# Moments of the first layer's norms: from VectorE's aggregates to GpSimd arithmetic over four tiles

**Profile.** One profiled execution on the slowest core, in us unless ns is written; L12 is line 12 of the kernel. 1 busy time (PEld: TensorE's weight loads), 2 busy tenths in 40 slices (PEclk: granted clock), 3 DMA queues, 4 the chain that ended last, 5 costly groups with the idle time before them and its releaser, 6 DMA issues. The chain is left out here.

```text
span 4060.8 us, 52981 instructions
## 1 busy us (share of the span) xinstructions
PE 3569.2 (88%) x12520; PEld 1269.3 (31%) x12520; DVE 3308.2 (81%) x5083; ACT 2381.5 (59%) x3655; POOL 2394.2 (59%) x1611
## 2 busy tenths in 40 slices
PE   6788888888788888888887899999999969999998
PEld 2222222222222222222222333333333324444444
DVE  6999999999999899999993588888888846566565
ACT  4767666766667567766662467766767723333333
POOL 3887888878888788878882122222222235444444
PEclk8999989888889889998897899999999979999999
DMA  4111211021111121011111212112112123222331
GB/s 152 63 48 47 67 65 63 32 68 63 63 50 44 68 68 63 29 65 63 64 56 51 71 60 62 46 51 63 46 51 63 51 70 116 90 89 90 102 119 53
DMA packets 146862, 268.71 MB, mean 66 GB/s; under 512 B 16550, under 2 KB 39966, under 8 KB 146238
## 3 DMA queue, kind: packets, MB, share of 16 engines
q1 hardware_dynamic: 146622, 266.59, 20.1%
HBM read 226.23 MB, written 38.34 MB: 65 GB/s over the span
## 5 line engine op out<-in xcount | busy, mean ns | idle before, releaser
L1093 POOL TENSOR_TENSOR state<-state,c_rep 128x1024 f32<-128x1024 f32 x512 | 1198.9, 2355 | 315.1 <-DVE state L939 299.2
L939 DVE TENSOR_TENSOR_SCAN state<-decay,p_drive 128x1024 f32<-128x1024 f32 x512 | 1170.8, 2287 | 60.0 <-DVE p_drive L931 17.3
L1829 DVE TENSOR_REDUCE row_max<-p_scores 128x1 f32<-128x512 f32 x1088 | 695.9, 682 | 202.7 <-PE p_scores L1544 177.6
L748 ACT ACTIVATE decay<-dt_rep,a_neg 128x511 f32<-128x511 f32 x1030 | 673.4, 712 | 83.7 <-DVE state L939 82.1
L1707 ACT ACTIVATE probs_T<-p_scores_T 128x512 f32<-128x512 f32 x1024 | 560.7, 597 | 252.5 <-PE p_scores_T L1568 232.2
L931 DVE TENSOR_TENSOR p_drive<-dtu_rep,p_b 128x1024 f32<-128x1024 f32 x512 | 627.6, 1226 | 62.7 <-issue 15.8
L492 PE MATMUL p_y<-state,w 128*32 128x512 f32 x2064 | 608.8, 672 | 43.0 <-DVE u L910 43.0
L2603 POOL TENSOR_TENSOR gated<-gated,route_rep 128x512 f32<-128x512 f32 x256 | 325.3, 1276 | 305.0 <-ACT gated L2345 298.5
L1544 PE MATMUL p_scores<-k_stack,q_stack 72*128 72x512 bf16 x1088 | 431.5, 401 | 32.5 <-DVE row_max L1829 24.2
L767 ACT ACTIVATE ffn_raw<-p_ffn,w 128x512 f32<-128x512 f32 x208 | 142.2, 684 | 518.2 <-PE p_ffn L552 249.7
L1568 PE MATMUL p_scores_T<-q_stack,k_stack 75*128 75x512 bf16 x1024 | 409.3, 400 | 14.9 <-ACT probs_T L1707 11.8
(11 more groups left out here) (231 smaller groups left out, 4563.0 us busy)
## 6 DMA issues: line engine op xcount, KB each, us to landing
route_rep<-route_scratch SPq DMA_DIRECT2D x256, 256.0 KB, 4.9
c_rep<-c_scratch SPq DMA_DIRECT2D x136, 256.0 KB, 3.1
dt_rep<-dt_scratch SPq DMA_DIRECT2D x130, 256.0 KB, 3.1
dtu_rep<-dt_scratch SPq DMA_DIRECT2D x130, 256.0 KB, 3.0
k_stack<-q_k_scratch SPq DMA_DIRECT2D x216, 96.0 KB
q_stack<-q_k_scratch SPq DMA_DIRECT2D x216, 96.0 KB
dt_scratch<-dt_dtu SPq DMA_DIRECT2D x34, 512.0 KB, 3.8
q_k_scratch<-q_k_parts SPq DMA_DIRECT2D x36, 384.0 KB, 2.9
```

What stands on the lines that cost most here:

```text
L748: nc.scalar.activation(dA[:, i % RA, 1:], dt_rep[:, k % 2, i % 2, 1:], ACT.Exp, scale=a_neg[:, i:i + 1]).then_inc(decayed.sem, 1)
L939: nc.vector.tensor_tensor_scan(flat(pair(hs, j)), flat(pair(dA, j)), flat(p_dr[:, :, :]), 0.0, ALU.mult, ALU.add).then_inc(scanned.sem, 1)
L1093: nc.gpsimd.tensor_tensor(pair(hs, j), pair(hs, j), crep[:, j % NG0, :].unsqueeze(1).broadcast_to([P, 2, T]), ALU.mult)\
L1829: nc.vector.tensor_reduce(mx[:, j, h:h + 1], p_s[i % 3][:, :], AX.X, ALU.max).then_inc(maxed.sem, 1)
```

**Starting point.**

| what | value |
|---|---|
| median of 3 runs | 4054.76 us (4050.65 to 4069.74) |
| the profiled execution's own time | 4062.62 us |
| its span | 4060.8 us |
| granted TensorE clock, mean share | 0.923 |
| VectorE busy, 115 to 2300 us (the first layer's loop, in the main) | 1949.30 of 2185 us |
| TensorE busy, the same stretch | 1833.52 us |
| GpSimd busy, the same stretch | 1714.39 us |
| ScalarE busy, the same stretch | 1403.21 us |

**Computes.**

```python
def _layernorm(x, axis=-1, eps=1e-05):
    m = jnp.mean(x, axis=axis, keepdims=True)
    v = jnp.var(x, axis=axis, keepdims=True)
    return (x - m) / jnp.sqrt(v + eps)

# _L0_attn_ref: rmsnorm, projection, causal convolution, silu, then
def step(h, inp):
    ut, dtt, Bt, Ct = inp
    dA = jnp.exp(dtt[..., None] * A)
    h = dA * h + dtt[..., None] * Bt[:, None, :] * ut[..., None]
    y = jnp.einsum('bdn,bn->bd', h, Ct)
    return (h, y)
...
x = x + _layernorm(_L0_attn_ref(_layernorm(x), ...))
x = x + _layernorm(_L0_ffn_ref(_layernorm(x), ...))
x = x + _layernorm(_L1_attn_ref(_layernorm(x), ...))
x = x + _layernorm(_L1_ffn_ref(_layernorm(x), ...))
```

**Change tried.** For each group of statistics VectorE issues its four BATCH_NORM_STATS as before (count, mean and count times variance of the even and of the odd elements), and the four BATCH_NORM_AGGREGATE behind them are gone, with the wait between the two. GpSimd combines the halves for the four tiles together: the sum and difference of the two means, the sum of the two spreads, the squared difference, the scalings. The variance is kept at four times its size until epsilon is added. The semaphores that VectorE signals for a group count one instead of two, those of GpSimd three more. The second layer's norms keep their aggregates.

```diff
@@ -152,7 +152,7 @@
     pick_b = sb_early("pick_b0", [P, NG0, P], BF16)
 
     st = sb("ln_stats", [P, 4, TJ, 6])
-    mv = sb("ln_mean_var", [P, 4, TJ, 2])
+    mean = sb("ln_mean", [P, 4, TJ])
     rs = sb("ln_rstd", [P, 4, TJ])
     nm = sb("ln_minus_mean", [P, 2, TJ])
     nb = sb("ln_bias", [P, 2, TJ])
...
@@ -856,11 +857,6 @@
             hold(dve)
             for j in range(TJ):
                 last = nc.vector.bn_stats(st[:, at, j, :], src(j))
-            last.then_inc(done.sem, 1)
-            dve.wait_ge(done.sem, done.at(s, 1))
-            hold(dve)
-            for j in range(TJ):
-                last = nc.vector.bn_aggr(mv[:, at, j, :], st[:, at, j, :])
             last.then_inc(done.sem, 1)
 
         def make_weights():
@@ -1018,29 +1014,45 @@
 
         def rstd(s, at, stats, var, to):
 
+
+            spread, total, twice = st[:, at, :, 0], st[:, at, :, 2], st[:, at, :, 3]
             pool.wait_ge(stats.sem, stats.at(s))
             hold(pool)
-            nc.gpsimd.tensor_scalar(to, mv[:, at, :, 1], LN_EPS, None, ALU.add).then_inc(var.sem, 1)
+            nc.gpsimd.tensor_tensor(spread, st[:, at, :, 1], st[:, at, :, 4], ALU.subtract)
+            nc.gpsimd.tensor_tensor(twice, st[:, at, :, 1], st[:, at, :, 4], ALU.add)
+            nc.gpsimd.tensor_tensor(total, total, st[:, at, :, 5], ALU.add).then_inc(var.sem, 1)
             pool.wait_ge(var.sem, var.at(s, 1))
+            hold(pool)
+            nc.gpsimd.tensor_tensor(spread, spread, spread, ALU.mult)
+            nc.gpsimd.tensor_scalar(total, total, 4.0 / D, None, ALU.mult).then_inc(var.sem, 1)
+            nc.gpsimd.tensor_scalar(mean[:, at, :], twice, 0.5, None, ALU.mult)
+            pool.wait_ge(var.sem, var.at(s, 2))
+            hold(pool)
+            nc.gpsimd.tensor_tensor(total, total, spread, ALU.add).then_inc(var.sem, 1)
+
+            pool.wait_ge(var.sem, var.at(s, MOMENTS))
+            hold(pool)
+            nc.gpsimd.tensor_scalar(to, total, 0.25, LN_EPS, ALU.mult, ALU.add).then_inc(var.sem, 1)
+            pool.wait_ge(var.sem, var.at(s, MOMENTS + 1))
             nc.gpsimd.tensor_tensor(to, to, half_neg[:, :], ALU.pow).then_inc(var.sem, 1)
 
         def a_scales(s, b):
 
 
-            r, v = rx[:, b, :], mv[:, 1, :, 1]
+            r, v = rx[:, b, :], st[:, 1, :, 2]
             pool.wait_ge(a_norm.sem, a_norm.at(s - 1))
             pool.wait_ge(h_norm.sem, h_norm.at(s - 2))
             rstd(s, 1, a_stats, a_var, r)
-            nc.gpsimd.tensor_scalar(nm[:, 0, :], mv[:, 1, :, 0], -1.0, None, ALU.mult).then_inc(a_var.sem, 1)
-            pool.wait_ge(a_var.sem, a_var.at(s, 3))
+            nc.gpsimd.tensor_scalar(nm[:, 0, :], mean[:, 1, :], -1.0, None, ALU.mult).then_inc(a_var.sem, 1)
+            pool.wait_ge(a_var.sem, a_var.at(s, MOMENTS + 3))
             nc.gpsimd.tensor_tensor(tmp[:, :], r, r, ALU.mult).then_inc(a_var.sem, 1)
             nc.gpsimd.tensor_tensor(bx[:, b, :], nm[:, 0, :], r, ALU.mult).then_inc(a_var.sem, 1)
-            pool.wait_ge(a_var.sem, a_var.at(s, 5))
+            pool.wait_ge(a_var.sem, a_var.at(s, MOMENTS + 5))
             nc.gpsimd.tensor_tensor(tmp[:, :], tmp[:, :], v, ALU.mult).then_inc(a_var.sem, 1)
-            pool.wait_ge(a_var.sem, a_var.at(s, 6))
+            pool.wait_ge(a_var.sem, a_var.at(s, MOMENTS + 6))
             hold(pool)
-            nc.gpsimd.tensor_scalar(tmp[:, :], tmp[:, :], RMS_EPS, None, ALU.add).then_inc(a_var.sem, 1)
-            pool.wait_ge(a_var.sem, a_var.at(s, 7))
+            nc.gpsimd.tensor_scalar(tmp[:, :], tmp[:, :], 0.25, RMS_EPS, ALU.mult, ALU.add).then_inc(a_var.sem, 1)
+            pool.wait_ge(a_var.sem, a_var.at(s, MOMENTS + 7))
             nc.gpsimd.tensor_tensor(tmp[:, :], tmp[:, :], half_neg[:, :], ALU.pow).then_inc(a_var.sem, 1)
             pool.wait_ge(a_var.sem, a_var.at(s))
             nc.gpsimd.tensor_tensor(s2[:, :], tmp[:, :], r, ALU.mult)
...
@@ -1101,10 +1113,10 @@
                 .then_inc(y_done.sem, 1)
 
         def normalize(s, t, at, var):
-            pool.wait_ge(var.sem, var.at(s, 2))
-            nc.gpsimd.tensor_tensor(t, t, mv[:, at, :, 0:1].broadcast_to([P, TJ, D]), ALU.subtract)\
+            pool.wait_ge(var.sem, var.at(s, MOMENTS + 2))
+            nc.gpsimd.tensor_tensor(t, t, mean[:, at, :].unsqueeze(2).broadcast_to([P, TJ, D]), ALU.subtract)\
                 .then_inc(var.sem, 1)
-            pool.wait_ge(var.sem, var.at(s, 3))
+            pool.wait_ge(var.sem, var.at(s, MOMENTS + 3))
             nc.gpsimd.tensor_tensor(t, t, rs[:, at, :].unsqueeze(2).broadcast_to([P, TJ, D]), ALU.mult)\
                 .then_inc(var.sem, 1)
@@ -1125,7 +1137,7 @@
         def f_scales(s):
             pool.wait_ge(f_norm.sem, f_norm.at(s - 1))
             rstd(s, 2, f_stats, f_var, rs[:, 2, :])
-            nc.gpsimd.tensor_scalar(nm[:, 1, :], mv[:, 2, :, 0], -1.0, None, ALU.mult).then_inc(f_var.sem, 1)
+            nc.gpsimd.tensor_scalar(nm[:, 1, :], mean[:, 2, :], -1.0, None, ALU.mult).then_inc(f_var.sem, 1)
             pool.wait_ge(f_var.sem, f_var.at(s))
             nc.gpsimd.tensor_tensor(nb[:, 1, :], nm[:, 1, :], rs[:, 2, :], ALU.mult).then_inc(f_rstd.sem, 1)
```

More of the change, by code:

```diff
@@ L199, in layer0 @@
     SETUP_FIRST, SETUP_VEC = 5, 13
+    MOMENTS = 3
     LATE_DMAS = 2
@@ L211, in layer0 @@
     mo_read = signal("vector", "mo_read", 1, 1)
-    mo_stats = signal("vector", "mo_stats", 2, 2)
-    mo_var = signal("gpsimd", "mo_var", 4, 4)
+    mo_stats = signal("vector", "mo_stats", 1, 1)
+    mo_var = signal("gpsimd", "mo_var", 4 + MOMENTS, 4 + MOMENTS)
     mo_added = signal("gpsimd", "mo_added", 1, 1)
-    a_stats = signal("vector", "a_stats", 2)
-    a_var = signal("gpsimd", "a_var", 8)
+    a_stats = signal("vector", "a_stats")
+    a_var = signal("gpsimd", "a_var", 8 + MOMENTS)
     a_rstd = signal("gpsimd", "a_rstd")
@@ L246, in layer0 @@
     c_here = [signal("sync", f"c_here{k}", 16 * NG0 // CL) for k in range(CL)]
-    f_stats = signal("vector", "f_stats", 2, 2)
-    f_var = signal("gpsimd", "f_var", 3, 3)
+    f_stats = signal("vector", "f_stats", 1, 1)
+    f_var = signal("gpsimd", "f_var", 3 + MOMENTS, 3 + MOMENTS)
     f_rstd = signal("gpsimd", "f_rstd", 1, 1)
@@ L266, in layer0 @@
     f3_read = signal("scalar", "f3_read", 1, 2)
-    fo_stats = signal("vector", "fo_stats", 2, 4)
-    fo_var = signal("gpsimd", "fo_var", 4, 8)
+    fo_stats = signal("vector", "fo_stats", 1, 2)
+    fo_var = signal("gpsimd", "fo_var", 4 + MOMENTS, 2 * (4 + MOMENTS))
     fo_added = signal("gpsimd", "fo_added", 1, 2)
```

**Estimate beforehand.** VectorE was taken to bound the first layer's loop. Removed aggregates (-33 us) and a longer wait for the mixer's addition (+27 us) summed to -6 us, so about 4049 us, between 4025 and 4080 in 8 cases of 10.

**After the run.** Slower: a run takes 0.66% more time than it did.

The changed kernel takes 4081.83 us (median of 7 runs, 4079.34 to 4090.08) against 4053.97 us before (7 runs, 4050.65 to 4069.74). The ratio is 1.0066, with a 95% interval of 1.0054 to 1.0079: 0.5 to 0.8% slower. The profiled execution has a span of 4083.0 us, against 4060.8 us.

A forecast was written before the change was run, and what follows sets the result against it.

The forecast's parts named there:

- VectorE bounds the loop: First layer's loop: drive and scan pairs, 1226 + 2287 ns, run almost without a gap, so what leaves VectorE leaves the span.
- The saving: VectorE in the loop: aggregates leave, 23.9 us busy and 9.5 us idle, 33 us, 0.53 us per group of four.
- The cost of a group on GpSimd: Seven more four-column operations per group, about 1.5 us, with two more semaphore waits about 1.7 us.
- the FFN's statistics would wait for the mixer's addition: VectorE's statistics of the FFN's norm read the mixer's addition; their wait grows by 1.7 us, in 16 steps 27 us.
- the other three groups only delay ScalarE's normalizing and the weighed states: GpSimd's groups other than the one ahead of the mixer's addition: delays mostly have slack; no cost in the sum.
- The way to slower that the forecast named: GpSimd 3.4 us further behind before softplus, reaching VectorE through p_y and p_b: 54 us, 4103 us; slower by over 0.5%: 0.17.

**Why the prediction was wrong: one of the four groups was priced at nothing.**

The forecast was 4049 us, no change that matters, with a range of 4025 to 4080 us. It came out at 4081.83 us against 4053.97, clear of noise and just above the range.

The main cause of the measured outcome: two of the four groups of moments, the one behind the mixer and the one ahead of the FFN, lie on paths that VectorE, the bounding engine, waits at. These two waits grew by 27.6 and 35.1 us in the first layer's loop, while the removed aggregates were worth 34.0 us. With those two groups given back to VectorE, and the other two left with GpSimd, the kernel took 0.9942 of the time before, where the whole change took 1.0066.

- That VectorE bounds the loop and that what leaves it shortens the span was right. With these two groups given back, both waits were gone and half of the aggregates still saved: 4035.96 us against 4058.31 us. Of the 28.8 us by which that loop was shorter than before, 17.0 were aggregates and 14.2 other idle time, against 2.5 us more of the two waits.
- The saving was forecast at 33 us. In the loop it measured 34.0 us (24.3 busy and 9.7 idle).
- The cost of a group on GpSimd was forecast at 1.7 us. In one step, from the weighing's end to the mixer's addition, it grew by 6.96 - 5.22 = 1.74 us. The forecast counted two more semaphore waits, the diff has three; only two of them stood idle, 0.18 and 0.20 us.
- That the FFN's statistics would wait for the mixer's addition by that much more, 27 us in 16 steps, was right: 27.6 us. With the group behind the mixer alone given back this wait was as before (8.7 us in the loop), and the kernel took 1.0007 of the time before.
- The step that failed: the sentence that the other three groups only delay ScalarE's normalizing and the weighed states, which mostly have slack. It put their cost at nothing, and no row was given for the slack. For the groups ahead of the mixer and behind the FFN together it held: with these two alone on GpSimd both waits were near those of before. For the group ahead of the FFN it did not. ScalarE runs its program in order; while it waits for that group's scales (22.7 us before, 67.6 us after, 16 times) its work on the next step's mixer stands behind: first u, the convolution's output. From there the delay passes through TensorE's projections, ScalarE's exp and GpSimd's arithmetic for dt, the scan's step sizes, to z, the mixer's gating branch, and back to TensorE. Behind z TensorE has the matmul for the third of the four products by the FFN's gate that VectorE makes in a step. VectorE waited 35.8 us for it, 16 times 2.24 us, where before it was 0.7 us. With the group ahead of the FFN alone given back it was 8.7 us, and 2.9 us with the one behind the mixer given back too, whose lateness also reaches these scales (43.2 and 23.8 us of ScalarE's wait). Slack has to be followed to the next instruction of VectorE that depends on it.
- The way to slower that the forecast named, GpSimd arriving late at its softplus work (dt) and TensorE then waiting for weighed states, priced at 54 us, was the wrong route. TensorE's wait for weighed states, between 500 and 2200 us, went from 28.2 only to 31.8 us. With the group behind the FFN alone given back, GpSimd did not begin that work earlier but waited 37.4 us for ScalarE's exp ahead of it (11.5 us with all four groups moved), and the kernel stayed at 1.0057. In one step, from the end of exp to the end of dt took 20.1 us before and after.

By the trace, part of the gate's wait is TensorE's clock. In one step of the changed kernel, the z and gate matmuls took 2.07 and 1.65 us at a granted clock of 0.56, and 1.13 and 1.02 us in the same place of the kernel before at 1.00; the difference is 1.57 us of the 2.22 us that VectorE waited for the gate's matmul. The Trainium skill, TensorE: Matmul & The Clock Gate, section "What's actually happening", names two states of this clock, 1.2 and 2.4 GHz: the slower one is the default, and activity releases it. The trace agrees, with the fall after 3.77 us of idle time. No run removed the clock's share alone, so its size is read from the trace and not tested. The slow clock does not make the wait by itself: in one step with both groups given back, the same matmuls took 1.38 and 1.91 us at 0.65, and VectorE waited 0.23 us.

In the two profiled executions the loop grew by 24.9 us and the whole span by 22.2 us. The medians differ by 27.9 us; single runs of the kernel before lie up to 19 us apart, so the difference between these figures is not explained.

One saving was in no forecast. At the first drive after each of the seven turns of the loop, whose body holds two steps, VectorE stood idle for 2.1 to 3.1 us before, 15.9 us in all; it was 8.5 us in the changed kernel and 6.9 to 8.4 us in the four kernels with one or two groups given back. This is most of the idle time that vanished ahead of the drives (55.5 us before, 45.7 to 48.2 us after). VectorE's program is shorter in all five, but what in the turn became shorter was not tried.

**What to carry to other kernels.**

Work taken off the bounding engine counts in full only where the bounding engine does not wait for the engine that inherits it. Ask it for each place where the work stands, not for the engine's average: follow the result through every in-order program it holds up, to the next instruction of the bounding engine. Here the same edit cost time in two of four places and saved it in the other two together, and moving only those two was 0.6% faster than the kernel before, about half of it by idle time that was not forecast.

**What the runs showed of the hardware that was not expected.**

- GpSimd's small operations on four columns in the changed kernel's moments cost nearly the same for an add, subtract or multiply (203 to 209 ns) and a scaling (198 to 235 ns); a power took 1038 ns. Three independent ones in a row overlap by about 0.05 us each (starts 0.15 to 0.16 us apart). One that waits for the one before it began 0.08 us after its end where the program has only the wait between them, and 0.18 to 0.28 us after it where it also counts up a semaphore there.
- Busy time is a poor guide to the gain. The Trainium skill, Perfetto Trace Analysis, section "Identifying the Most-Contended Engine", says to optimize the engine of highest occupancy first. Of the loop's engines that was VectorE; its busy time fell from 1935.5 to 1911.8 us, and the loop became 24.9 us longer. The trace agrees with the choice of engine, as both of the waits that decided the time are VectorE's; taking busy time from it was not enough here.
- A stall of 3.8 us on TensorE was paid for twice: as the wait, and in the matmuls behind it, the gate's taking 1.64 to 1.92 us in five steps, against 1.02 us in one step of the kernel before. The kernel before had such a stall too, at a place where VectorE did not wait: in that step 2.62 us of idle time were followed by 4.2 us at a granted clock of 0.59. Over the whole loop the granted clock was no lower after the change (0.92, and 0.90 before).
